# Turning the rows of the last feed-forward stage by DMA instead of on TensorE

## The chip, the cores and the metric

The kernel runs on one core of a Trainium2 chip. The metric is the device time of one execution, in microseconds (us); of several runs the median counts. The profile comes from one more execution, recorded by the hardware profiler.

## The reference

Two layers, each a cross-attention and a feed-forward part, over x of 32 x 128 tokens x 256 features. The change touches only the last part, which is a layer norm, a linear map up to 1024 features, a butterfly network, a GELU, a second butterfly network, a linear map back to 256 features and the residual:

```python
x = x + _L1_ffn_ref(_layernorm(x, axis=-1), L1_ffn_W_exp, L1_ffn_b_exp, ...)

def _L1_ffn_ref(x, W_exp, b_exp, up_weights, up_bias, down_weights, W_con, b_con, down_bias):
    h = jnp.einsum('bsd,dh->bsh', x, W_exp) + b_exp
    h = butterfly(h, up_weights, D_HIDDEN)
    h = jax.nn.gelu(h + up_bias, approximate=False)
    h = butterfly(h, down_weights, D_HIDDEN)
    y = jnp.einsum('bsh,hd->bsd', h, W_con) + b_con
    return y + down_bias
```

The butterflies are linear, so earlier stages of the kernel fold them into two weight matrices: `wup` (256 x 1024) and `wdp` (1024 x 256).

## The kernel before

The program is a row of stages, each a block in which the five engines run their own instruction lists and meet only in semaphores. The last block (lines 1721 to 1925) is the stage of the change. It takes the 32 token tiles of 128 rows in 16 pairs; `t` counts pairs, `j` is 0 or 1 within a pair, `NP` is 16, `FC` is 8 (blocks of 128 hidden features) and `C` is 2 (halves of the 256 features).

For each pair the work is this.

- SP loads the pair's rows into `x6` (line 1751) and stores the finished rows `o6` to the output (line 1758). Both wait for `s_o6`, the count of finished tiles.
- VectorE (DVE) takes means and variances (`stats`, lines 1791 and 1795), GpSimd (POOL) turns the variance into 1/sqrt (lines 1771 and 1774), and DVE writes the normalised rows `n6` in float32 (line 1820).
- TensorE (PE) transposes the rows against an identity into the PSUM tiles `T6` (`tr`, line 1881), so that features lie on partitions.
- ScalarE (ACT) writes the high half of each value as float16 (line 1857), and DVE the rest, value minus high half (line 1827). Both go to `T6s`, which has two buffers. `s_e6` counts the tiles whose rest is written.
- `up(t, k, b)` (line 1891) makes one block of 128 hidden features: 6 matmuls of 256 columns, high x high, high x low and low x high over two feature halves, into one of four PSUM tiles `H6`.
- ACT applies the GELU to a block (line 1863) and writes the high half of two blocks (line 1868); DVE writes their low half (line 1832) into `g6`.
- `down(t, k, j, half)` (line 1903) takes 12 matmuls; two of them finish one tile of `Y6`. DVE's `finish` adds residual and bias (lines 1803 and 1806).

The order on each engine is written by hand. Body `t` on PE is up 0, 1; down of pair t-1 (tile 0, first half); up 2, 3; `tr` of pair t+1; down (tile 0, second half); up 4, 5; down (tile 1); up 6, 7; down (tile 1). On DVE the body starts with `n6` of pair t+1 and then goes through q = 0 to 3: the low half of GELU blocks 2q and 2q+1 each time, behind that of q = 1 also `finish` of tile 0 of pair t-1 and `stats` of pair t+2, ahead of that of q = 2 the rest for `T6s` of pair t+1, and at the end `finish` of tile 1. `steps` runs bodies 4 to 11 as a hardware loop of four bodies, and the others one after another.

The first `up` of a pair waits for `T6s` of that pair:

```python
pe.wait_ge(s_e6, 2 * t + 2 + BASE_2)
```

Of the kernel before, what the change touches and what calls it, by code (L numbers as in the profile page):

```python
# [4 lines left out]
F32 = mybir.dt.float32  # L5
F16 = mybir.dt.float16
BF16 = mybir.dt.bfloat16
I32 = mybir.dt.int32
ALU = mybir.AluOpType
# [4 lines left out]
P = 128  # L14
D = 256
C = D // P
# [3 lines left out]
HI, LO = 0, 1  # L20
# [8 lines left out]
def due(count):  # L29

    return not isinstance(count, int) or count > 0
# [25 lines left out]
def build_program(nc, x, ctx_in, Wr, rb, W1, W2, W3, Ws1, Ws2, Ws3, w_cq, b_cq, w_c, b_c, w_q, b_q,  # L57
# [32 lines left out]
    with ctx:  # L90
# [1629 lines left out]
        with ExitStack() as ph:  # L1720
            sb = lambda name, shape, dt=F32: ph.enter_context(nc.sbuf_tensor(name, shape, dt))
            x6 = sb("x6", [P, 4, 2, D])
            n6 = sb("n6", [P, 2, 2, D])
            T6s = sb("T6s", [P, 2, 2, C, 2, P], F16)
            gf = sb("gf", [P, 4, 2, 2 * P])
            g6 = sb("g6", [P, 2, 2, FC, 2 * P], F16)
            o6 = sb("o6", [P, 2, 2, D])
            bo6 = sb("bo6", [P, 3, D])
            T6 = [ph.enter_context(nc.psum_tensor(f"T6{i}", [P, C, P], F32)) for i in range(2)]
            H6 = [ph.enter_context(nc.psum_tensor(f"H6{i}", [P, 2 * P], F32)) for i in range(4)]  # L1730
            Y6 = [ph.enter_context(nc.psum_tensor(f"Y6{i}", [P, D], F32)) for i in range(2)]
            s_b6, BASE_B = s_kf, 2
# [5 lines left out]
            s_ost, BASE_S = s_x1st, 16 * (NB // 2)  # L1738
            s_x6h, BASE_X = s_xh3, 0
            s_gh, s_gl, BASE_G = s_fh, s_fl, 2 * NP  # L1740
            RANGE6 = (-4, NP + 1, 4, NP - 4, 4)
            with nc.Block() as block:
                @block.sync
                def _(sp):
                    as_rows = lambda a: a.rearrange("(o d) -> o d", o=1).broadcast_to([P, D])

                    def body(t, k):
                        if onp(t + 4):
                            if due(2 * t + 2):
                                sp.wait_ge(s_o6, 2 * t + 2 + BASE_1)  # L1750
                            sp.dma_start(x6[:, k, :, :], x3_d[bass.ds((t + 4) * 2, 2), :, :].rearrange("t p n -> p t n")  # L1751
                                         ).then_inc(s_l6[k], 16)
                        if isinstance(t, int) and t == -2:
                            sp.dma_start(bo6[:, 0, :], as_rows(b_con)).then_inc(s_w6, 16)
                            sp.dma_start(bo6[:, 1, :], as_rows(dn_bias)).then_inc(s_w6, 16)
                        if onp(t):
                            sp.wait_ge(s_o6, 2 * t + 2 + BASE_1)
                            sp.dma_start(out[bass.ds(t * 2, 2), :, :].rearrange("t p n -> p t n"),
                                         o6[:, k % 2, :, :]).then_inc(s_ost[k % 2], 16)

                    steps(sp, *RANGE6, body)
                    for j in range(2):
                        sp.wait_ge(s_ost[j], 16 * (NP // 2) + BASE_S)
# [20 lines left out]
                @block.vector  # L1784
                def _(dve):

                    def stats(t, a):
                        if onp(t):
                            dve.wait_ge(s_l6[a], (t - a) * 4 + 16 + BASE_L)
                            for j in range(2):  # L1790
                                nc.vector.bn_stats(st6[:, a, j, :], x6[:, a, j, :]).then_inc(s_mv6, 1)  # L1791
                            for j in range(2):
                                dve.wait_ge(s_mv6, 4 * t + 1 + j + BASE_2)
                                take_wait(nc.vector)
                                nc.vector.bn_aggr(mv6[:, a, j, :], st6[:, a, j, :]).then_inc(s_mv6, 1)  # L1795

                    def finish(t, a, j):
                        if onp(t):
                            dve.wait_ge(s_y6, 2 * t + 1 + j + BASE_2)
                            if whole(t) and t == 0:  # L1800
                                dve.wait_ge(s_l6[0], 16 + BASE_L)
                            dve.wait_ge(s_ost[a % 2], (t - a % 2) * 8 + BASE_S)
                            nc.vector.scalar_tensor_tensor(o6[:, a % 2, j, :], Y6[j][:, :], wdesc[:, 1:2],  # L1803
                                                           x6[:, a, j, :], ALU.mult, ALU.add).then_inc(s_a6, 1)
                            dve.wait_ge(s_a6, 2 * t + 1 + j + BASE_1)
                            nc.vector.tensor_tensor(o6[:, a % 2, j, :], o6[:, a % 2, j, :], bo6[:, 2, :],  # L1806
                                                    ALU.add).then_inc(s_o6, 1)

                    def body(t, k):
                        if isinstance(t, int) and t == 1:  # L1810
                            dve.wait_ge(s_b6, 1 + BASE_B)
                        q = lambda n: (k + n) % 4
                        if onp(t + 1):
                            a = q(1)
                            dve.wait_ge(s_rs6, 2 * t + 4 + BASE_2)
                            if due(2 * t):
                                dve.wait_ge(s_t6, 2 * t + BASE_2)
                            rows = first if whole(t) and t == -1 else x6[:, a, :, :]
                            for j in range(2):
                                nc.vector.tensor_scalar(n6[:, a % 2, j, :], rows[:, j, :], mv6[:, a, j, 0:1],  # L1820
                                                        rs6[:, a, j, 1:2], ALU.subtract, ALU.mult).then_inc(s_n6, 1)
                        for q in range(FC // 2):
                            if q == 2 and onp(t + 1):
                                for j in range(2):
                                    a = (k + 1) % 2
                                    dve.wait_ge(s_x6h, 2 * t + 3 + j + BASE_X)
                                    nc.vector.scalar_tensor_tensor(T6s[:, a, LO, :, j, :], T6[j][:, :, :], XS,  # L1827
                                                                   T6s[:, a, HI, :, j, :], ALU.mult,
                                                                   ALU.subtract).then_inc(s_e6, 1)
                            if onp(t):  # L1830
                                dve.wait_ge(s_gh, FC // 2 * t + q + 1 + BASE_G)
                                nc.vector.scalar_tensor_tensor(  # L1832
                                    g6[:, k % 2, LO, 2 * q:2 * q + 2, :], gf[:, q, :, :], GS,
                                    g6[:, k % 2, HI, 2 * q:2 * q + 2, :], ALU.mult, ALU.subtract).then_inc(s_gl, 1)
                            if q == 1:
                                finish(t - 1, (k - 1) % 4, 0)
                                if not (whole(t) and t < 0):
                                    stats(t + 2, (k + 2) % 4)
                        finish(t - 1, (k - 1) % 4, 1)
                        if whole(t) and t == -1:  # L1840
                            stats(1, 1)

                    steps(dve, *RANGE6, body)

                @block.scalar
                def _(act):
# [2 lines left out]

                    def body(t, k):  # L1850
                        for q in range(FC // 2):
                            if q == 2 and onp(t + 1):
                                for j in range(2):
                                    act.wait_ge(s_t6, 2 * t + 3 + j + BASE_2)
                                    if due(FC * t):
                                        act.wait_ge(s_h6, FC * t + BASE_2)
                                    nc.scalar.mul(T6s[:, (k + 1) % 2, HI, :, j, :], T6[j][:, :, :], XS).then_inc(s_x6h, 1)
                            if onp(t):
                                for j in range(2):
                                    b = 2 * q + j  # L1860
# [10 lines left out]

                @block.tensor
                def _(pe):
                    def tr(t, k):
                        if onp(t):
                            pe.wait_ge(s_n6, 2 * t + 2 + BASE_1)
                            if due(2 * t):
                                pe.wait_ge(s_e6, 2 * t + BASE_2)
                            for j in range(2):
                                for c in range(C):  # L1880
                                    last = nc.tensor.transpose(T6[j][:, c, :], n6[:, k % 2, j, c * P:(c + 1) * P], ident[:, :])  # L1881
                                last.then_inc(s_t6, 1)

                    def up(t, k, b):
                        if onp(t):
                            pe.wait_ge(s_e6, 2 * t + 2 + BASE_2)
                            if due(FC * t + b - 3):
                                pe.wait_ge(s_g6, FC * t + b - 3 + BASE_2)
                            for i, (wp, xp) in enumerate(PARTS):
# [20 lines left out]
                    def body(t, k):  # L1910
# [2 lines left out]
                        down(t - 1, k + 1, 0, 0)  # L1913
                        up(t, k, 2)
                        up(t, k, 3)
                        tr(t + 1, k + 1)
                        down(t - 1, k + 1, 0, 1)
                        up(t, k, 4)
                        up(t, k, 5)
# [36 lines left out]
```

## Time and profile before

| what | value |
|---|---|
| median of 3 runs | 1091.04 us (1091.02 to 1094.96) |
| the profiled execution, whole | 1091.95 us |
| its span, first to last instruction | 1090.1 us |
| PE busy in the span | 989.7 us, 91% |
| DVE, ACT, POOL busy | 727.1, 552.0 and 561.1 us |
| mean granted TensorE clock | 0.977 of full speed |
| the last stage, first PE instruction to the end | 905.1 to 1090.1 us |

The profiled execution takes 1.85 us more than its span, and 0.9 us more than the median of the runs. A share of busy time is a mean over stages with different limits; what bounds the last stage is read from the chain of work that ended last, in that stage. Times within the stage are given from the start of the span.

### The profile page before, as it was taken

To read this page: it belongs to the slowest core of one execution; us is meant where nothing else is said; L and a number is where in the kernel's file an instruction comes from. 1 tells how busy PE (TensorE), PEld (TensorE's weight loads), DVE (VectorE), ACT (ScalarE), POOL (GpSimd) and SP (SyncE) were. 2 spreads that over 40 slices of the span, in tenths; PEclk is the share of its full clock that TensorE was granted. 3 is DMA by queue.
4 is the path that set the end of the run, shared out by engine and by line. 5 is a ranking of instruction groups with operands and counts; after the bars stand their busy time and mean duration, and the time that the engine had idled before them with its cause. 6 is when DMAs were issued, how large, how long until landed. Compare 5 with 4: busy or idle time off the path is not lost. (4 is left out here: it accounts for less than half of the span.)

```text
span 1090.1 us, 27288 instructions
## 1 busy us (share of the span) xinstructions
PE 989.7 (91%) x9398; PEld 769.7 (71%) x9398; DVE 727.1 (67%) x1700; ACT 552.0 (51%) x1123; POOL 561.1 (51%) x743
## 2 busy tenths in 40 slices
PE   4999999668999799999999999949999986999998
PEld 3666666457888566666666666638888875989897
DVE  6999999747777344444444446469999964565653
ACT  5999999633555233333322223234434425666664
POOL 6777777204756399999970591067666411000000
PEclk9999999989999899999999999969999998999999
DMA  4554444246998645544111112224434211111110
GB/s 140 158 165 153 154 152 142 94 145 220 382 376 288 189 160 181 175 174 136 59 55 53 50 50 61 91 88 126 135 117 131 88 49 50 54 45 52 45 50 29
DMA packets 113819, 137.96 MB, mean 127 GB/s; under 512 B 12352, under 2 KB 102432, under 8 KB 111904
## 3 DMA queue, kind: packets, MB, share of 16 engines
q1 hardware_dynamic: 104464, 101.63, 29.3%
q0 software_dynamic: 9232, 34.67, 9.5%
q8 instruction: 79, 1.29, 0.5%
q14 instruction: 44, 0.36, 0.1%
HBM read 83.96 MB, written 52.30 MB: 125 GB/s over the span
## 5 line engine op out<-in xcount | busy, mean ns | idle before, releaser
L1114 ACT CAST hT<-HT 128x512 f16<-128x512 f32 x71 | 41.6, 586 | 185.1 <-PE HT L1056 185.1
L1063 PE MATMUL Ye<-wm,hT 128*128 x852 | 105.1, 273 | 1.7 <-DVE hT L1148 1.5
L1063 PE MATMUL Ge<-wm,xT 128*128 x426 | 104.8, 383 | 1.0 <-DVE xT L1152 1.0
L1063 PE MATMUL Ue<-wm,xT 128*128 x426 | 104.5, 382 | 0.0
L1063 PEld LDWEIGHTS Ye<-wm,hT 128*128 128x128 f16 x852 | 83.0, 98 | 25.8 <-issue 3.0
L936 POOL DMA_INDIRECT xs_d<-ht,slot x64 | 67.2, 1051 | 60.9 <-DVE slot L852 30.9
L1863 ACT ACTIVATE gf<-H,bup,wdesc 128x256 f32<-128x256 f32 x128 | 71.9, 564 | 50.4 <-DVE g L1832 33.8
L1891 PE MATMUL H<-T6s,wm 128*128 128x256 f16 x768 | 95.2, 275 | 0.9 <-DVE T6s L1827 0.9
L1903 PE MATMUL Y<-wm,g 128*128 128x256 f16 x768 | 93.8, 273 | 1.7 <-DVE g L1832 1.7
L1832 DVE SCALAR_TENSOR_TENSOR g<-gf,g 128x512 f16<-128x512 f32 x64 | 44.2, 692 | 68.4 <-ACT g L1868 68.4
L353 DVE TENSOR_REDUCE nmx<-S 128x8 bf16<-128x1024 f32 x64 | 78.4, 1225 | 10.0 <-PE S L532 7.1
L1353 POOL DMA_INDIRECT yg<-ys_d,slot x64 | 64.4, 1006 | 39.0 <-POOLq L1002 21.8
L1891 PEld LDWEIGHTS H<-T6s,wm 128*128 128x128 f16 x768 | 75.8, 99 | 10.7 <-DVE T6s L1827 1.3
L1903 PEld LDWEIGHTS Y<-wm,g 128*128 128x128 f16 x768 | 75.0, 98 | 10.8 <-DVE g L1832 2.3
L1148 DVE TENSOR_TENSOR hT<-HT,hT 128x512 f16<-128x512 f32 x71 | 49.1, 691 | 46.1 <-ACT hT L1114 46.1
L1771 POOL TENSOR_TENSOR rs<-mv,epsc 128x2 f32<-128x2 f32 x15 | 2.9, 197 | 142.5 <-DVE mv L1795 142.5
L1152 DVE SCALAR_TENSOR_TENSOR xT<-XB,xT 128x256 f16<-128x256 f32 x71 | 30.1, 424 | 67.2 <-ACT xT L1125 67.2
L1119 ACT ACTIVATE sg<-Ge 128x512 f32<-128x512 f32 x71 | 42.4, 597 | 53.0 <-PE Ge L1063 53.0
L431 ACT ACTIVATE pT<-ST 128x1024 f32<-128x1024 f32 x64 | 67.8, 1059 | 1.0 <-PE ST L564 0.9
L1063 PEld LDWEIGHTS Ge<-wm,xT 128*128 128x128 f16 x426 | 41.9, 98 | 36.3 <-issue 2.4
L1063 PEld LDWEIGHTS Ue<-wm,xT 128*128 128x128 f16 x426 | 42.0, 99 | 35.2 <-issue 1.1
L1159 DVE SCALAR_TENSOR_TENSOR he<-Ue,sg 128x512 f32<-128x512 f32 x71 | 49.0, 691 | 19.2 <-PE Ue L1063 19.2
(272 smaller groups left out, 2491.8 us busy)
## 6 DMA issues: line engine op xcount, KB each, us to landing
stage<-in_L_ffn_W_dram SPq DMA_DIRECT2D x24, 512.0 KB, 8.4
xs_d<-zeros SPq DMA_DIRECT2D x36, 256.0 KB, 2.5
ys_d<-ye SPq DMA_DIRECT2D x71, 128.0 KB, 1.7
xe<-xs_d SPq DMA_DIRECT2D x69, 128.0 KB, 2.3
bw<-in_L_ffn_up_weights_dram POOLq DMA_DIRECT2D x7, 1024.0 KB, 5.6
bw<-_L_ffn_down_weights_dram POOLq DMA_DIRECT2D x7, 1024.0 KB, 5.1
xb<-in_x_dram SPq DMA_DIRECT2D x32, 128.0 KB, 2.4
cb<-in_ctx_dram SPq DMA_DIRECT2D x32, 128.0 KB, 2.5
```

The costliest lines, as they stand in the source:

```text
L353: V.tensor_reduce(nmx[:, h, :, 0:HP2], S[:, :, :, :], AX.X, ALU.max, negate=True).then_inc(s_mx, 1)
L431: A.activation(pT[:, h, :, :, :], ST[:, :, :, :], ACT.Exp, scale=DH ** -0.5).then_inc(s_exp, 1)
L936: nc.gpsimd.indirect_dma_start(out=xs_d[:, :], out_offset=bass.IndirectOffsetOnAxis(ap=slot[:, j, 2 * t + i:2 * t + i + 1], axis=0), in_=h ...
L1063: last = nc.tensor.matmul(bank, left[:, xp, c, :], wm[:, kind, bass.ds(e, 1), wp, c * width:(c + 1) * width], start=i == 0 and c == 0, sto ...
L1119: nc.scalar.activation(sg4[:, t % 2, :], Ge[t % 2][:, :], ACT.Silu, scale=1 / (XS * WS)).then_inc(s_sl4, 1)
L1148: nc.vector.tensor_tensor(hT[:, (t - 1) % 2, LO, :, :], HT[:, :, :], hT[:, (t - 1) % 2, HI, :, :], ALU.subtract).then_inc(s_hTe, 1)
L1159: STT(he[:, t % 2, :], Ue[t % 2][:, :], ES / (XS * WS), sg4[:, t % 2, :], ALU.mult, ALU.mult).then_inc(s_he, 1)
L1353: nc.gpsimd.indirect_dma_start(out=yg[:, p % 2, j, k, :], out_offset=None, in_=ys_d[:, :], in_offset=bass.IndirectOffsetOnAxis(ap=slot[:, ...
L1832: nc.vector.scalar_tensor_tensor(g6[:, k % 2, LO, 2 * q:2 * q + 2, :], gf[:, q, :, :], GS, g6[:, k % 2, HI, 2 * q:2 * q + 2, :], ALU.mult, ...
L1863: nc.scalar.activation(gf[:, q, j, :], H6[b % 4][:, :], ACT.Gelu, bias=bup[:, b:b + 1], scale=wdesc[:, 0:1]).then_inc(s_g6, 1)
L1891: last = nc.tensor.matmul(H6[b % 4][:, :], wup[:, c, wp, b * P:(b + 1) * P], T6s[:, k % 2, xp, c, :, :], start=i == 0 and c == 0, stop=i = ...
L1903: last = nc.tensor.matmul(Y6[j][:, :], g6[:, k % 2, xp, half * FC // 2 + b, j * P:(j + 1) * P], wdp[:, half, wp, b * D:(b + 1) * D], start ...
```

## The change

The normalised rows are split into high and low float16 halves before they are turned, in rows, into a new SBUF tile `n6h`. ACT writes the high half at q = 1 of its body (before: at q = 2), straight from `n6`, and DVE the rest at the same place as before. SP then turns a pair with two transposing DMAs, one a tile, from `n6h` into `T6s`. Each takes 128 rows of 512 float16 values (high and low half, 128 KB) and writes four blocks of 128 x 128. They are issued when DVE has written the rest of both tiles (`s_e6`) and when the last `up` that reads that buffer of `T6s` is done (`s_h6`). `up` waits for the DMAs' semaphore `s_T6`. `tr`, its PSUM tiles and its waits go. The loop of bodies 4 to 11 is written out.

```diff
+            n6h = sb("n6h", [P, 2, 2, 2, D], F16)
-            T6 = [ph.enter_context(nc.psum_tensor(f"T6{i}", [P, C, P], F32)) for i in range(2)]
-            RANGE6 = (-4, NP + 1, 4, NP - 4, 4)
+            s_T6, BASE_T = s_yst, [16 * ((NE + 1 - j) // 2) for j in range(2)]
+            RANGE6 = (-4, NP + 1, NP, NP, 4)
 # sync, body(t, k)
+                        if onp(t + 2):
+                            a = k % 2
+                            sp.wait_ge(s_e6, 2 * t + 6 + BASE_2)
+                            if due(FC * (t + 1)):
+                                sp.wait_ge(s_h6, FC * (t + 1) + BASE_2)
+                            for j in range(2):
+                                sp.dma_start_transpose(T6s[:, a, :, :, j, :].rearrange("p l c n -> p (l c) n"),
+                                                       n6h[:, a, j, :, :].rearrange("p l n -> p (l n)")
+                                                       ).then_inc(s_T6[a], 16)
                         if onp(t + 4):
 # vector, q == 2
-                                    nc.vector.scalar_tensor_tensor(T6s[:, a, LO, :, j, :], T6[j][:, :, :], XS,
-                                                                   T6s[:, a, HI, :, j, :], ALU.mult,
+                                    nc.vector.scalar_tensor_tensor(n6h[:, a, j, LO, :], n6[:, a, j, :], XS,
+                                                                   n6h[:, a, j, HI, :], ALU.mult,
                                                                    ALU.subtract).then_inc(s_e6, 1)
 # scalar
-                            if q == 2 and onp(t + 1):
+                            if q == 1 and onp(t + 1):
+                                a = (k + 1) % 2
+                                if due(t - 1):
+                                    act.wait_ge(s_T6[a], (t - 1 - a) * 16 + 32 + BASE_T[a])
                                 for j in range(2):
-                                    act.wait_ge(s_t6, 2 * t + 3 + j + BASE_2)
-                                    if due(FC * t):
-                                        act.wait_ge(s_h6, FC * t + BASE_2)
-                                    nc.scalar.mul(T6s[:, (k + 1) % 2, HI, :, j, :], T6[j][:, :, :], XS).then_inc(s_x6h, 1)
+                                    act.wait_ge(s_n6, 2 * t + 3 + j + BASE_1)
+                                    nc.scalar.mul(n6h[:, a, j, HI, :], n6[:, a, j, :], XS).then_inc(s_x6h, 1)
 # tensor
-                    def tr(t, k):
...
                     def up(t, k, b):
                         if onp(t):
-                            pe.wait_ge(s_e6, 2 * t + 2 + BASE_2)
+                            pe.wait_ge(s_T6[k % 2], (t - k % 2) * 16 + 32 + BASE_T[k % 2])
...
                         up(t, k, 3)
-                        tr(t + 1, k + 1)
                         down(t - 1, k + 1, 0, 1)
```

On PE, in the bodies of the middle of the stage, H are the `up` matmuls, Y the `down` matmuls and T the transposes. Before, one body and the start of the next:

```order
L1891 MATMUL H<-T6s,wm 128x256 x12
L1903 MATMUL Y<-wm,g 128x256 x12
L1891 MATMUL H<-T6s,wm 128x256 x12
L1881 MATMUL T<-ident,n 128x128 x4
L1903 MATMUL Y<-wm,g 128x256 x12
L1891 MATMUL H<-T6s,wm 128x256 x12
L1903 MATMUL Y<-wm,g 128x256 x12
L1891 MATMUL H<-T6s,wm 128x256 x12
L1903 MATMUL Y<-wm,g 128x256 x12
```

In the changed kernel the same body is eight groups of twelve matmuls, H and Y in turn, with nothing between the second H and the second Y; no other instruction of PE moves.

On SP, the issues of the middle bodies in the changed kernel, with the semaphores that they wait for (`s_eq` is `s_e6`, `s_sc` is `s_h6`, `s_x1` is `s_o6`); before, there were only the load and the store:

```order
L1755 DMA_TRANSPOSE T6s<-n6h 128x4x128 [waits s_sc,s_eq]
L1755 DMA_TRANSPOSE T6s<-n6h 128x4x128
L1761 DMA x<-x_d 128x2x256 [waits s_x1]
L1768 DMA out_dram<-o 128x2x256 [waits s_x1]
L1755 DMA_TRANSPOSE T6s<-n6h 128x4x128 [waits s_sc,s_eq]
L1755 DMA_TRANSPOSE T6s<-n6h 128x4x128
L1761 DMA x<-x_d 128x2x256 [waits s_x1]
L1768 DMA out_dram<-o 128x2x256 [waits s_x1]
```

Two transposing DMAs now stand ahead of each load and store, with waits of their own.

On ACT, one body of the changed kernel (gf is the GELU, g the high half of it, n6h the high half of the rows):

```order
L1872 ACTIVATE gf<-H,bup,wdesc 128x256 x2
L1877 ACTIVATE g<-gf 128x512
L1866 ACTIVATE n6h<-n 128x256 x2
L1872 ACTIVATE gf<-H,bup,wdesc 128x256 x2
L1877 ACTIVATE g<-gf 128x512
L1872 ACTIVATE gf<-H,bup,wdesc 128x256 x2
L1877 ACTIVATE g<-gf 128x512
```

The pair that writes the high half of the rows stood behind the second g before, and now stands behind the first.

## Rows read from the trace of the kernel before

**Rows 1.** The page: busy us by engine, share of the span, instructions.
```profile
PE 989.7 (91%) x9398; PEld 769.7 (71%) x9398; DVE 727.1 (67%) x1700; ACT 552.0 (51%) x1123; POOL 561.1 (51%) x743
```

**Rows 2.** The chain that ended last: start, length, engine, tile, line.
```profile
949.66 1.31 PE H L1891 x12
...
953.59 0.44 PE T L1881 x4
...
960.58 1.31 PE H L1891 x12
...
1062.76 0.44 PE T L1881 x4
...
1078.95 0.57 ACT gf L1863
...
1080.21 0.70 DVE g L1832
```

**Rows 3.** Timeline of that body: start, length, engine, instruction, [idle before].
```profile
951.11 0.73 DVE L1820 TENSOR_SCALAR n<-x,mv,rs 128x256 f32<-128x256 f32 x2
...
951.69 0.63 ACT L1868 ACTIVATE g<-gf 128x512 f16<-128x512 f32 x1
...
953.05 1.14 ACT L1863 ACTIVATE gf<-H,bup,wdesc 128x256 f32<-128x256 f32 x2 [0.73 <-DVE g L1832]
...
954.76 0.64 ACT L1857 ACTIVATE T6s<-T 128x256 f16<-128x256 f32 x2
954.89 0.69 DVE L1832 SCALAR_TENSOR_TENSOR g<-gf,g 128x512 f16<-128x512 f32 x1 [1.84 <-ACT g L1868]
...
956.36 0.75 DVE L1791 BATCH_NORM_STATS2 st<-x 128x6 f32<-128x256 f32 x2
...
957.24 0.75 DVE L1827 SCALAR_TENSOR_TENSOR T6s<-T,T6s 128x256 f16<-128x256 f32 x2
...
961.69 0.42 DVE L1806 TENSOR_TENSOR o<-o,bo 128x256 f32<-128x256 f32 x1
...
962.14 0.37 SPq L1751 DMA_DIRECT2D x<-x_d  x1
```

**Rows 4.** DMA issues of the whole kernel: count, KB each, median us to landing.
```profile
ys_d<-ye SPq DMA_DIRECT2D x71, 128.0 KB, 1.7
...
x<-x_d SPq DMA_DIRECT2D x16, 256.0 KB, 3.0
...
xs_d<-ht,slot POOLq DMA_INDIRECT x64, 5.8
```

**Rows 5.** Timeline of the stage's start.
```profile
906.25 0.85 DVE L1827 SCALAR_TENSOR_TENSOR T6s<-T,T6s 128x256 f16<-128x256 f32 x2 [1.20 <-ACT T6s L1857]
...
907.16 4.20 PE L1891 MATMUL H<-T6s,wm 128*128 128x256 f16 x24 [0.94 <-DVE T6s L1827]
...
927.66 1.47 PE L1891 MATMUL H<-T6s,wm 128*128 128x256 f16 x12
```

**Rows 6.** PE's timeline, two earlier stages: idle time ahead in brackets.
```profile
232.80 1.47 PE L726 MATMUL G<-hp,wsm 128*128 128x256 f16 x12 [2.00 <-DVE hf L875]
...
364.23 0.66 PE L1047 MATMUL XB<-ident,first 128*128 128x128 f32 x2 [3.10 <-PEq L677]
365.91 2.74 PE L1063 MATMUL Ge<-wm,xT 128*128 x6 [1.02 <-DVE xT L1152]
```

**Rows 7.** Windows there: length, PE busy (instructions), granted clock, DMA share, GB/s.
```profile
233.00:235.00 2.00, 2.00 (x21) 1.00 0.12 38
...
363.00:364.00 1.00, 0.00 (x0) 0.98 0.28 98
364.00:365.00 1.00, 0.66 (x2) 0.50 0.00 0
...
370.00:371.00 1.00, 1.00 (x4) 0.61 1.42 245
```

**Rows 8.** Timeline near the end: the last pair's rows.
```profile
1065.52 0.75 DVE L1827 SCALAR_TENSOR_TENSOR T6s<-T,T6s 128x256 f16<-128x256 f32 x2
```

More of the change, by code:

```diff
@@ L1815, in body @@
                             dve.wait_ge(s_rs6, 2 * t + 4 + BASE_2)
-                            if due(2 * t):
-                                dve.wait_ge(s_t6, 2 * t + BASE_2)
                             rows = first if whole(t) and t == -1 else x6[:, a, :, :]
@@ L1873, in _ @@
                 def _(pe):
-                    def tr(t, k):
[L1875 to L1882, printed above, removed]
                     def up(t, k, b):
                         if onp(t):
-                            pe.wait_ge(s_e6, 2 * t + 2 + BASE_2)
+                            pe.wait_ge(s_T6[k % 2], (t - k % 2) * 16 + 32 + BASE_T[k % 2])
                             if due(FC * t + b - 3):
```

## The prediction

> **What bounds the kernel now.** First the page: PE is busy for 91% of the span [rows 1]. That is a mean over stages, so the chain that ended last decides, read where the change lies. In the last stage it is PE alone: up, down and transposes follow each other without a gap, from the body that starts at 949.66 to the next at 960.58, 10.92 us a body [rows 2]. Eight groups of twelve matmuls take 1.31 us each, and the four transposes 0.44 us. The transposes at 953.59 and at 1062.76 are ten bodies apart, 10.92 us each, although the first lies in the hardware loop and the second in bodies that are already written out: writing out the loop is worth nothing in either direction. So here any time taken off PE is a gain, as long as nothing else becomes late.
>
> Second, the timeline of that body, for what comes late next [rows 3]. The number to see is the end of DVE's last write for the next pair: 957.24 + 0.75 = 957.99, which is 8.33 us into the body. The next body needs it at 10.92, so 2.59 us are to spare. Today nothing lies between that write and the matmul; in the changed kernel two transposing DMAs do.
>
> **What goes.** The transposes: 0.44 us in each of bodies 1 to 14, 6.2 us in all (those of pairs 0 and 1 lie in the start, below). A body could then last 8 x 1.31 = 10.48 us, and the spare time from 8.33 us on shrinks to 2.15 us.
>
> **What moves on ACT and DVE: nothing on the path.** ACT's two high halves take 0.64 us for a pair [rows 3]. They now stand ahead of the GELU that starts at 953.05, where ACT waited 0.73 us, and the rows that they read are ready (951.11 + 0.73 = 951.84) before ACT comes to them (951.69 + 0.63 = 952.32). They fit that wait; were it gone, the GELU and all of the 8.33 us would come up to 0.64 us later. DVE's rest reads SBUF in place of PSUM; the nearest row, DVE's normalisation from SBUF, costs 0.73 us for two against 0.75, so I take no change. The 8.33 us are set by DVE's list: the GELU's rest from 954.89 on, `finish`, `stats` from 956.36 on, then this write. That list follows PE's matmuls of the same body, so a late body start moves it along.
>
> **What is added: two DMAs between 8.33 us and the next `up`.** Call the time from DVE's last write to PE's first `up` L. SP is free by then: its load and store of the body before go out just behind DVE's end of a tile (961.69 + 0.42, then SP at 962.14, 0.03 us later [rows 3]), near the start of a body, and only then does it wait for the next pair's turn. Queued behind the new wait are the load of four pairs ahead and the store; with a load needing 3.0 us to land [rows 4] they stay early.
>
> No operation of the trace turns data by DMA, and none moves SBUF to SBUF, so L is bounded. From below: the second issue follows the first by one issue (0.37 us [rows 3]) and lands like the quickest plain DMA of the same 128 KB, 1.7 us [rows 4]: with the 0.03 us of reaction L = 2.1. From above: each DMA lands like the slowest row of 128 KB, the scatter of 128 rows by index, 5.8 us [rows 4], and the second begins only when the first has landed: L = 11.6. In between, with both in flight at once: 0.03 + 0.37 + a landing. A turned block scatters each row over many partitions, as neither plain row does, but it needs no index list; I take the middle of 1.7 and 5.8, 3.8, and so **L = 4.2 us**.
>
> **The sum.** A body lasts the longer of 10.48 and 8.33 + L = 12.53 us, 1.61 more than now. PE waits 12.53 - 10.48 = 2.05 us in each. Before such a wait of 2.00 us in an earlier stage the granted clock was still full afterwards (1.00), while a wait of 3.10 us brought it to 0.50 [rows 6, 7]: at 2.05 us I let it stay.
>
> The start costs more, since nothing covers L there. Before, DVE's rest for pair 0 ended at 907.10, `up` began at 907.16 and body 2 at 927.66 [rows 5]. After: `up` of pair 0 at 907.10 + 4.2 = 911.3. The rest for pair 1 comes 4.20 us for the first four `up` at the low clock [rows 5], 1.96 us from the GELU of the last block to the end of DVE's rest of it (1078.95 to 1080.21 + 0.70 [rows 2]) and 1.63 us for `stats` and rest (956.36 to 957.99 [rows 3]) later: 7.8 us, at 919.1. Body 1 starts at 923.3. PE has then waited some 5 us, more than the 3.10 us of [rows 6], so the clock is low again; in that stage it came back at about 370.6, 4.7 us after steady work began at 365.91 [rows 6, 7], which costs half of that, 2.3 us. Rest for pair 2: 923.3 + 8.33 + 2.3 = 933.9, body 2 at 938.1. That is 10.5 us later than before (in general 3L - 2.1).
>
> Bodies 2 to 13 add 12 x 1.61 = 19.3 us. Body 14 has no `stats`, so its rest ends earlier: the row at 1065.52 + 0.75 against the body's start, 1062.76 - 3 x 1.31 = 1058.83, is 7.44 us [rows 2, 8]; 7.44 + 4.2 - 10.92 = 0.7 us. Body 15 and the tail have no transposes today and stay as they are. Sum: 10.5 + 19.3 + 0.7 = **30.5 us slower**. Against the profiled execution of 1091.95 us that is 1122.4; it lies 0.9 us above the median, and against the median it is **1121.5 us**.
>
> **The rivals.**
>
> *The turn is hidden* (not slower). If the pair lands at the lower bound, L = 2.1, it fits the 2.15 us that are to spare, and PE keeps 10.48 us a body: 12 x (-0.44) - 0.44, with 3 x 2.1 - 2.1 = 4.2 us for the start: -1.5 us, 1089.5 us. For it: the amount of data is that of a plain DMA. Against: it takes the best landing of the whole trace, by a DMA that does more, and every microsecond of L beyond 2.15 counts twelve times. It decides at L = 2.6: there a body lasts as long as now. Faster by 0.5% would need the start to be nearly free too. The Trainium skill speaks for this rival (Advanced Engine Details and Errata, X-Bar Transpose (TRN2)): transposing DMAs on this chip are as fast as regular ones. No row here shows one.
>
> *The clock falls as well.* With a landing as slow as the scatter's, L is nearer to 5.8 than to 4.2, PE waits 8.33 + 5.8 - 10.48 = 3.65 us in each body, longer than the 3.10 us that took the clock to 0.50, and each body starts at half speed. By the two recoveries in the rows (24 `up` matmuls in 4.20 us where 2 x 1.31 is usual, 1.6 us lost; 2.3 us above) a body loses some 2.0 us more, and that time also delays the rest: start 3 x 5.8 - 2.1 = 15.3, bodies 12 x (5.8 - 2.59 + 2.0) = 62.5, last 4.3: +82 us, 1173 us. It decides where the wait passes between 2.0 and 3.1 us, at L of 4.2 to 5.2. My forecast sits at its lower edge.
>
> *The two DMAs go one after another*, or piece by piece: L = 11.6, and by the same terms 32.7 + 12 x 11.0 + 10.1 = +175 us, 1266 us. For it: both DMAs stand in one queue and cut the data small; against: plain DMAs of this queue, as the loads at the start, are issued into each other's flight. Here the Trainium skill speaks against the change (VectorE: DVE Perf Modes, The three transpose paths): a 128 x 128 block of 16-bit values takes 390 ns on TensorE and 1309 ns by DMA, and it advises TensorE where PSUM will do as a destination. The row for TensorE here is cheaper still, 0.44 us for four float32 blocks; by the page's figure eight blocks one after another would be an estimated 10.5 us, near this rival's L, and eight side by side 1.3 us, below my lower bound.
>
> **How the numbers follow.** Chances: forecast (L from 2.6 to about 5, clock kept) 0.50, clock falls 0.23, one after another 0.12, hidden 0.15. A measurement of this kernel tells about 0.5%, 5.5 us, from no change. The forecast's own range is L = 2.6 to 5.0, 3L - 2.1 + 12 (L - 2.59) and the last body: about +5 to +43 us, 1096 to 1134. The range of 8 in 10 takes in the hidden case and the clock's: 1089 to 1190; what is above it is the serial case. Slower: all but the hidden cases and the lowest edge of the forecast, 0.85; the same 0.12; faster 0.03.
>
> **What would show it.** Right: PE without T, and at each body's start an idle stretch of about 2 us released by the DMA into T6s; bodies 12.5 us apart; DVE's rest still about 8.3 us into the body; ACT's high halves ahead of the second GELU pair, without delay; T6s landing some 4 us after the first issue; granted clock 1.00 from body 2 on. Wrong: bodies of 10.5 us and no wait (hidden); a granted clock of 0.5 at the body starts (clock); landings of 6 us and more (serial), or a rest that comes much earlier or later than 8.3 us, which would mean that I misread DVE's list.

## The result, and the profile after

The changed kernel takes 1120.19 us (median of 8 runs) against 1091.43 us in the same series: 28.8 us more, a ratio of 1.0262, with a 95% interval of 1.0246 to 1.0278. The forecast was 1121.5.

The page's shares show the kind of change first: of the chain that ended last, PE's share fell by half, and DMA, DVE, ACT and SP stand in it. The costliest group is now `up`, with 43.5 us of idle time ahead of it, where it had 0.9. Before:

```profile
PE 15%; DVE 0%; DMA 0%; ACT 0%; issue 0%; POOL 0%; SPq 0%; ACTq 0%
...
L1891 PE MATMUL H<-T6s,wm 128*128 128x256 f16 x768 | 95.2, 275 | 0.9 <-DVE T6s L1827 0.9
```

After:

```profile
PE 7%; DMA 4%; DVE 3%; ACT 2%; SPq 2%; issue 1%; ACTq 0%
...
L1890 PE MATMUL H<-T6s,wm 128*128 128x256 f16 x768 | 96.8, 278 | 43.5 <-DMA T6s<-n6h 43.5
```

The same chain over one body of the middle (start, length, what) answers to [rows 2] and [rows 3]:

```profile
977.71 0.57 ACT gf L1872
...
978.31 0.64 ACT g L1877
...
979.58 0.49 DVE o L1813
...
980.52 0.66 DVE st L1801 x2
...
981.32 0.74 DVE n6h L1835 x2
...
982.07 1.20 SPq L1755
...
983.31 2.55 DMA T6s<-n6h
...
985.90 1.48 PE H L1890 x12
```

This is the whole path from body to body: GELU, DVE's `finish` and `stats`, the rest of the rows, SP's first issue, then the second DMA's landing (which holds its own issue), then `up`. Only the first third of the body is still PE's.

PE in the timeline of the start, of the middle and of the end, with two rows of other engines: ACT's first instruction of the stage, and DVE's rest for pair 1 (start, length, instruction, idle time ahead in brackets):

```profile
903.24 1.28 ACT L1856 ACT_TABLE_LOAD   x1 [13.85 <-PEq L1322]
...
909.80 6.99 PE L1890 MATMUL H<-T6s,wm 128*128 128x256 f16 x48 [14.83 <-DMA T6s<-n6h]
...
917.50 0.73 DVE L1835 SCALAR_TENSOR_TENSOR n6h<-n,n6h 128x256 f16<-128x256 f32 x2
...
922.07 2.74 PE L1890 MATMUL H<-T6s,wm 128*128 128x256 f16 x12 [5.28 <-DMA T6s<-n6h]
...
936.65 1.48 PE L1890 MATMUL H<-T6s,wm 128*128 128x256 f16 x12 [1.67 <-DMA T6s<-n6h]
...
973.57 1.48 PE L1890 MATMUL H<-T6s,wm 128*128 128x256 f16 x12 [1.64 <-DMA T6s<-n6h]
...
1084.87 1.49 PE L1890 MATMUL H<-T6s,wm 128*128 128x256 f16 x12 [1.69 <-DMA T6s<-n6h]
1096.90 1.48 PE L1890 MATMUL H<-T6s,wm 128*128 128x256 f16 x12 [1.37 <-DMA T6s<-n6h]
```

Body 2 starts at 936.65, body 14 at 1084.87: 12.35 us a body, where [rows 2] had 10.92. In the body from 973.57 the rest ends at 981.32 + 0.73 = 982.05, 8.48 us into it, and `up` starts at 985.90: L, the time from DVE's last write to the first `up`, is 3.85 us.

SP's issues and their landing, and PE's windows at the start and in the middle (length, PE busy, granted clock, DMA share, GB/s):

```profile
L1755 SPq DMA_TRANSPOSE T6s<-n6h x32: 1195/1258/1509, 905.9 to 1093.8; - x32
...
DMA to landing us min/median/max: 2.4/2.5/3.1
```

```profile
918.00:922.00 4.00, 0.00 (x0) 0.74 0.33 66
922.00:926.00 4.00, 3.93 (x19) 0.50 0.19 66
...
940.00:1000.00 60.00, 51.60 (x467) 1.00 0.23 60
```

One transposing DMA holds SP for 1.26 us (min, median, max in ns) and lands 2.5 us after its issue began. The clock is at 0.50, half of full speed, after the wait of 5.28 us, and at 1.00 in the middle, with its waits of 1.7 us.

### The profile page after: what moved, and what is told of

Same layout as the page of the kernel before. It is cut to its first block and busy times, and to the rows that moved or that the text cites. A ratio compares the mean times of both kernels' runs of the same rounds, so it can differ in the third digit from the quotient of the medians.

```text
span 1117.3 us, 26866 instructions
## 1 busy us (share of the span) xinstructions
PE 986.8 (88%) x9334; PEld 762.2 (68%) x9334; DVE 725.4 (65%) x1700; ACT 552.3 (49%) x1123; POOL 564.2 (50%) x743
## 5 line engine op out<-in xcount | busy, mean ns | idle before, releaser
L1890 PE MATMUL H<-T6s,wm 128*128 128x256 f16 x768 | 96.8, 278 | 43.5 <-DMA T6s<-n6h 43.5
```

Of the source, the lines that this page charges most:

```text
L1890: last = nc.tensor.matmul(H6[b % 4][:, :], wup[:, c, wp, b * P:(b + 1) * P], T6s[:, k % 2, xp, c, :, :], start=i == 0 and c == 0, stop=i = ...
```

## The experiments

**Only the loop written out.** An edit of the kernel before:

```diff
-            RANGE6 = (-4, NP + 1, 4, NP - 4, 4)
+            RANGE6 = (-4, NP + 1, NP, NP, 4)
```

> The kernel before with its loop of bodies 4 to 11 written out, and nothing else. My theory: the loop cost nothing, PE runs 10.92 us a body in either form, 1091 us, ratio 1.000. Rival: longer straight code has to be fetched while PE waits, and part of the 28.8 us comes from there: 1096 us or more.

Measured: 1090.84 us against 1091.68, ratio 0.999, 0.9978 to 1.0002. The loop is worth nothing that can be told.

**No turn at all.** The kernel after, without the DMAs and with the halves written straight into `T6s` (ACT then waits for the last `up` that reads the buffer, not for a DMA):

```diff
-                                sp.dma_start_transpose(T6s[:, a, :, :, j, :]...
...
-                                    nc.scalar.mul(n6h[:, a, j, HI, :], n6[:, a, j, :], XS)...
+                                    nc.scalar.mul(T6s[:, a, HI, :, j, :], n6[:, a, j, :]..., XS)...
...
-                            pe.wait_ge(s_T6[k % 2], (t - k % 2) * 16 + 32 + BASE_T[k % 2])
+                            pe.wait_ge(s_e6, 2 * t + 2 + BASE_2)
```

> The changed kernel without the two DMAs: ACT and DVE write the halves straight into T6s in rows, at the places where the changed kernel splits them, and the first up waits for DVE's rest as in the kernel before. The rows are not turned at all, which is left out. My theory: all of the loss is the time L between DVE's rest and the landing; without it PE runs 10.48 us a body, 6.2 us less than before in bodies 1 to 14, and some 1.6 us less in the start: 1083.5 us. Rival: the move of ACT's halves ahead of the second GELU pair, or the reads from SBUF, hold DVE up: bodies of more than 11 us and a time above 1095 us.

Measured: 1084.85 us, ratio 0.9934 (0.9916 to 0.9952). In the middle PE never waits:

```profile
940.00:1000.00 60.00, 60.00 (x552) 1.00 0.18 53
```

So the shifted high halves and the reads from SBUF cost nothing, and all of the loss is between DVE's rest and the landing. This is also what a wholly hidden turn can win in this order of work: some 7 us.

**Plain DMAs of the same bytes.**

```diff
-                                sp.dma_start_transpose(T6s[:, a, :, :, j, :].rearrange("p l c n -> p (l c) n"),
-                                                       n6h[:, a, j, :, :].rearrange("p l n -> p (l n)")
...
+                                sp.dma_start(T6s[:, a, :, :, j, :].rearrange("p l c n -> p (l c) n"),
+                                             n6h[:, a, j, :, :].rearrange("p l (c n) -> p (l c) n", n=P)
...
```

> The changed kernel with each transposing DMA replaced by a plain DMA of the same bytes in pieces of 256 bytes, n6h to T6s. The rows land without being turned, which is left out. What is priced is the turning. If a transposing DMA is as quick as a regular one, as one rival of the prediction had it: issue 1.25 us and landing 2.5 us as in the changed kernel, L = 3.85 us, 1120 us. My theory: the price lies in SP's issue, 1.25 us instead of 0.37; a plain pair has L of 0.4 + 2.0 to 2.5 = 2.4 to 2.9 us, bodies of 10.9 to 11.4 us, and 16 times 1.0 to 1.4 us less: 1098 to 1104 us.

Measured: 1106.71 us, one run, above the 1098 to 1104 that I expected. The DMA's own line with its landing, then one body:

```profile
L1755 SPq DMA_DIRECT2D T6s<-n6h x32: 594/631/693, 907.1 to 1082.2; - x32
...
DMA to landing us min/median/max: 2.3/2.3/2.9
```

```profile
954.72 0.73 DVE L1835 SCALAR_TENSOR_TENSOR n6h<-n,n6h 128x256 f16<-128x256 f32 x2
...
958.53 1.48 PE L1890 MATMUL H<-T6s,wm 128*128 128x256 f16 x12 [0.90 <-DMA T6s<-n6h]
```

L is 958.53 - 955.45 = 3.08 us, a little over what I expected, since a plain issue in 256-byte pieces holds SP for 0.63 us where a load takes 0.37 [rows 3]. L counts once in each of bodies 2 to 14 and three times in the start, 16 times in all: 16 x (3.85 - 3.08) = 12.3 us of the measured 13.5. So my expectation that the price lies in the issue holds for only a fifth of L: four fifths are the trip itself, which a plain DMA would pay as well.

**DVE's rest one step earlier.** One number:

```diff
-                            if q == 2 and onp(t + 1):
+                            if q == 1 and onp(t + 1):
```

> The changed kernel with one number changed: DVE writes the rest of the rows at q = 1 of its body, ahead of the GELU's rest, finish and stats, instead of at q = 2. My theory: DVE sits idle there, the rest ends some 4.3 us into the body instead of 8.5, both DMAs land at about 8.1 us and are hidden; PE runs 10.48 us a body. 13 bodies times 1.85 us, and about 7 us in the start, come back: 1088 us, a little faster than the kernel before. Rival: turning by DMA holds up what else uses the memory at that time, or the write delays the GELU's rest on DVE, so that PE waits for g6: bodies above 11 us and a time above 1095 us.

Measured: 1090.28 us, ratio 0.9986 (0.9978 to 0.9995). The stage's first instruction, the start of body 1 and of body 2, and one body of the middle with the start of the next:

```profile
903.28 1.28 ACT L1856 ACT_TABLE_LOAD   x1 [13.85 <-PEq L1322]
...
919.48 2.71 PE L1890 MATMUL H<-T6s,wm 128*128 128x256 f16 x12 [2.83 <-DMA T6s<-n6h]
...
931.64 1.47 PE L1890 MATMUL H<-T6s,wm 128*128 128x256 f16 x12
...
973.56 1.47 PE L1890 MATMUL H<-T6s,wm 128*128 128x256 f16 x12
...
976.94 0.75 DVE L1835 SCALAR_TENSOR_TENSOR n6h<-n,n6h 128x256 f16<-128x256 f32 x2
977.72 2.50 SPq L1755 DMA_TRANSPOSE T6s<-n6h  x2
...
984.04 1.47 PE L1890 MATMUL H<-T6s,wm 128*128 128x256 f16 x12
```

The rest now ends at 976.94 + 0.75 = 977.69, 4.13 us into the body, and the next body starts 10.48 us after this one, without a wait, although the same DMAs run: they are not slow for what runs beside them, they were late. 30 us of the two kernels' difference hang on this place in DVE's list. It stays 5 us above the kernel that doesn't turn. Its list of waits (who for whom, us in total, times, longest) holds two for the DMA, both ahead of the first two bodies, so what is left lies in the start:

```profile
PE H L1890 <- DMA T6s<-n6h: 17.7, 2, 14.9
```

Body 2 begins 931.64 - 903.28 = 28.36 us after the stage's first instruction, still 5.0 us later than in the kernel before the change. The start gave back 5.0 us and not the 7 that I expected.

**One DMA for both tiles.**

```diff
-            T6s = sb("T6s", [P, 2, 2, C, 2, P], F16)
+            T6s = sb("T6s", [P, 2, 2, 2, C, P], F16)
...
+                            sp.dma_start_transpose(T6s[:, a, :, :, :, :].rearrange("p j l c n -> p (j l c) n"),
+                                                   n6h[:, a, :, :, :].rearrange("p j l n -> p (j l n)")
...
```

> The changed kernel with one transposing DMA of 128 x 1024 values a pair in place of two of 128 x 512 (the tile index moves ahead of the halves in T6s). Where SP's issue time comes from: if it goes with the pieces of a DMA, one issue takes some 2.5 us, lands some 3.8 us after its start, L stays 3.85 us and the time 1120 us. Rival: 1.25 us is what one issue costs whatever its size; then L is 2.6 to 3.0 us, PE waits 0.4 to 0.8 us, and the time is 1100 to 1107 us.

Measured: 1107.48 us, ratio 1.0148 (1.0132 to 1.0163). My theory of the issue fell, and the rival held for the issue:

```profile
L1754 SPq DMA_TRANSPOSE T6s<-n6h x16: 1232/1232/1847, 905.7 to 1082.1; - x16
...
DMA to landing us min/median/max: 3.1/3.1/3.2
```

```profile
954.06 0.73 DVE L1834 SCALAR_TENSOR_TENSOR n6h<-n,n6h 128x256 f16<-128x256 f32 x2
...
957.96 1.49 PE L1889 MATMUL H<-T6s,wm 128*128 128x256 f16 x12 [0.99 <-DMA T6s<-n6h]
```

An issue costs 1.23 us for twice the data too. The landing grows from 2.5 to 3.1 us, but the second issue is gone: L is 957.96 - 954.79 = 3.17 us, a little above the rival's 2.6 to 3.0, and so is the time. 16 x (3.85 - 3.17) = 10.9 us of the measured 12.7. `up` now reads `T6s` in another layout, but its matmuls last as long as before (a median of 273 ns in both).

**One and two more transposing DMAs ahead of the two**, into a tile that nobody reads (shown for two; for one it is `range(1)`):

```diff
...
+                            for j in range(2):
+                                sp.dma_start_transpose(Tx[:, a, j, :, :],
+                                                       n6h[:, a, j, :, :].rearrange("p l n -> p (l n)")
+                                                       ).then_inc(s_T6[a], 16)
...
```

> The changed kernel with one more transposing DMA a pair, of the first tile's rows into a tile that nobody reads, issued ahead of the two. It makes L longer by one issue, 1.25 us, so that PE waits 2.9 us a body instead of 1.67. My theory: every microsecond of L beyond the spare time counts once a body and three times in the start, 16 x 1.25 = 20 us: 1140 us if the granted clock stays at full speed. Rival: a wait of 2.9 us is long enough for the clock to fall, as one of 2.83 us did in the start of rest_early, and each body loses up to 2 us more: up to 1166 us.

> The changed kernel with two more transposing DMAs a pair, of the same rows into a tile that nobody reads, issued ahead of the two. L grows by two issues, 2.5 us, and PE waits 4.2 us a body. Here the clock's rival of the prediction must show, if it is one: with the clock at full speed 16 x 2.5 = 40 us more, 1160 us; with the clock at 0.5 at each body's start, as after 3.10 us of waiting in an earlier stage, 1.6 to 2.3 us a body more, 1181 to 1192 us.

Measured: 1145.44 and 1190.26 us, one run each. With one more, the time is 25.3 us above that of the changed kernel, where I expected 20 at full clock. The waits ahead of bodies 2 to 14 are 2.96 to 3.45 us; nine of them leave the clock alone and four don't (the length of the twelve matmuls tells it, 1.48 us at full speed and 2.74 at half; where the clock falls within a group, the next one is long):

```profile
1008.06 1.48 PE L1895 MATMUL H<-T6s,wm 128*128 128x256 f16 x12 [3.17 <-DMA T6s<-n6h]
...
1021.69 1.49 PE L1895 MATMUL H<-T6s,wm 128*128 128x256 f16 x12 [2.98 <-DMA T6s<-n6h]
...
1035.72 1.64 PE L1895 MATMUL H<-T6s,wm 128*128 128x256 f16 x12 [3.37 <-DMA T6s<-n6h]
1037.15 2.77 PE L1907 MATMUL Y<-wm,g 128*128 128x256 f16 x12
...
1051.02 2.74 PE L1895 MATMUL H<-T6s,wm 128*128 128x256 f16 x12 [2.98 <-DMA T6s<-n6h]
...
1123.27 1.48 PE L1895 MATMUL H<-T6s,wm 128*128 128x256 f16 x12 [2.09 <-DMA T6s<-n6h]
```

The clock fell behind the two longest waits, 3.37 and 3.45 us, and again in the body right after each of them, where the wait was 2.98 and 2.99 us.

With two more, PE waits 4.3 us, and in every body from 2 on the clock falls, at its start or a little later:

```profile
945.25 2.35 PE L1895 MATMUL H<-T6s,wm 128*128 128x256 f16 x12 [4.30 <-DMA T6s<-n6h]
...
978.47 2.74 PE L1895 MATMUL H<-T6s,wm 128*128 128x256 f16 x12 [4.31 <-DMA T6s<-n6h]
...
988.53 0.73 DVE L1840 SCALAR_TENSOR_TENSOR n6h<-n,n6h 128x256 f16<-128x256 f32 x2
...
995.70 2.74 PE L1895 MATMUL H<-T6s,wm 128*128 128x256 f16 x12 [4.26 <-DMA T6s<-n6h]
...
1148.98 2.74 PE L1895 MATMUL H<-T6s,wm 128*128 128x256 f16 x12 [4.30 <-DMA T6s<-n6h]
```

There the rest ends 989.26 - 978.47 = 10.79 us into the body, 2.3 us later than the 8.48 of the changed kernel, and L is 6.44 us. On average over twelve bodies it is (1148.98 - 945.25) / 12 = 16.98 us a body, 2.06 us more than 8.48 + 6.44. So 16 x (6.44 - 3.85) = 41 us come from L, and the other 29 of the 70 us from the clock, 14 bodies at 2.06. The clock's rival is real: at waits of 4.3 us it costs 2 us a body, and at waits of about 3 us it strikes in some bodies only.

**The version that follows.** DVE's rest early, and pairs 0 and 1 turned on TensorE:

```diff
-                        if onp(t + 2):
+                        if t >= 0 and onp(t + 2):
...
+                    def tr(t, k):
+                        if 0 <= t < 2:
...
+                            if t < 2:
+                                pe.wait_ge(s_e6, 2 * t + 2 + BASE_2)
+                            else:
+                                pe.wait_ge(s_T6[k % 2], (t - k % 2) * 16 + BASE_T[k % 2])
```

> The kernel with DVE's rest at q = 1 (rest_early), and with pairs 0 and 1 turned on TensorE as in the kernel before, since nothing covers a DMA in the start; pairs 2 to 15 are turned by DMA. My theory: what rest_early still loses against the loss-free case lies in the start alone, where its body 2 began 5.0 us later than before, counted from the stage's first instruction. That comes back, and one transpose group less in body 1: 1085 us, as the kernel that turns nothing (1084.9). Rival: the DMAs cost something in the steady bodies too that the trace of rest_early doesn't show: 1088 us or more.

Measured: 1084.72 us against 1091.20, ratio 0.9942 (0.9929 to 0.9956): faster than both kernels, and level with the one that turns nothing (0.9934). PE is busy throughout while the DMAs run:

```profile
940.00:1000.00 60.00, 60.00 (x552) 1.00 0.33 73
```

## Why the prediction was right

The mechanism was the forecast one, and each term has a row. *The floor of a body*: 10.48 us forecast, 10.48 measured where the turn is hidden. *When the rest ends*: 8.33 us into the body forecast, 8.48 measured; behind a wait the first twelve matmuls take 1.48 us of the chain instead of 1.31 [rows 2], and DVE's list follows them. *L*: 4.2 forecast, 3.85 measured; the value was near, its make-up was not. I had 0.37 us for the second issue's delay and a landing of 3.8 us; measured are 1.2 us of delay and a landing of 2.5. The middle of the bounds came out near because two errors cancelled, which was luck. *A body*: 12.53 forecast, 12.35 measured, so 12 bodies cost 17.2 us instead of 19.3. *The clock*: kept at waits of 1.7 us, lost in the start, as forecast.

*The start* is counted from the stage's first instruction. That is at 903.24 after; before, it was this one:

```profile
904.28 1.28 ACT L1848 ACT_TABLE_LOAD   x1 [13.85 <-PEq L1322]
```

Body 2 begins 936.65 - 903.24 = 33.41 us in, against 23.38 before [rows 5]: 10.0 us, forecast 10.5. *Body 14*: 1.1 us instead of 0.7. Sum 28.3 us, forecast 30.5; the spans differ by 27.2, because this execution reached the stage 1.0 us sooner. That moves by about 2 us between profiles of these kernels and isn't the change's.

Of the rivals, *hidden* needed L below 2.15 us; even plain DMAs take 3.08, so it was further off than its chance of 0.15 said. It comes true when the spare time grows instead. *The two DMAs one after another* is refuted: the second issue begins 1.2 us after the first, whose landing takes 2.5, and L is 3.85 us. *The clock falls* was the nearest, but the forecast's 2.05 us was not at its edge, as I had put it: with one DMA more, a wait of 2.09 us left the clock full. Nor did the length of a wait decide alone: the clock fell after 2.83 us in the start of `rest_early` and not after 3.17 us in the middle of the run with one DMA more.

On the Trainium skill's two rules: that transposing DMAs are as fast as regular ones (Advanced Engine Details and Errata, X-Bar Transpose (TRN2)) agrees with the landing, 2.5 us against 2.3 for the plain copies, and not with the issue, 1.26 against 0.63 us. That a 128 x 128 block takes 1309 ns by DMA (the Trainium skill, VectorE: DVE Perf Modes, The three transpose paths) is no price per block: one DMA of eight blocks landed in 3.1 us.

## What to carry to other kernels

Work moved from a bound engine to a DMA pays only if the data is ready a whole trip ahead of its reader: read from the timeline where the last write ends and how much is to spare, and move that write before moving the work. A late trip is paid for in every body, and in full at a stage's start, where the old way can stay. Two issues on one queue are two issue times, so one larger DMA can beat two.

## What was not expected

A transposing issue held SP for some 1.25 us (median 1.26), whether it moved 128 rows of 512 or of 1024 values (1.23); a plain one took 0.37 us for a load and 0.63 us when cut into 256-byte pieces. And waits of the same 2.98 us left the granted clock at full speed in one body and at half in another of the same execution; the one that lost it stood right behind a body that had lost it after 3.37 us. The next body, behind 2.96 us, kept the clock, so what tells them apart stays open.
